# Padded key rows written by VectorE copies, and another order of VectorE's first instructions

## The edit

The one-hot rows of `k_split` are written by two VectorE copies, one for each buffer, that read `head_keys` with the window dimension broadcast; the 16 loads are gone, and with them SyncE's wait for `head_keys`. TensorE waits for the copy of its buffer in the first `shifted_scores` of each of blocks 0 and 1. VectorE's order changes: the two copies to `wqk0` come ahead of block 0's statistics, `clear_keys(0)` after `gn_apply(0, 0)`, `clear_keys(1)` after `attn_mask`, `pad_keys(0)` ahead of block 1's statistics, and `pad_keys(1)` last before the rounds.

```diff
-        kpad_loaded = sem("kpad_loaded")
+        kpad_set = sem("kpad_set")
...
                 load(lam_in[:, n, :], a, lam_loaded)
-            sp.wait_ge(kpad_step, 3)
-            for u in range(2):
-                for w in range(NW):
-                    load(k_split[u][KROWS:KROWS + MROWS, :, :, w, :].rearrange("p b h s -> p (b h) s"),
-                         head_keys[:, :, :, :].rearrange("p b h s -> p (b h) s"), kpad_loaded)
...
                 pe.wait_ge(max_packed, NP * (2 * k + u) + p + 1)
-                if is_first(k) and u == 0 and p == 0:
-                    pe.wait_ge(kpad_loaded, 16 * 2 * NW)
+                if is_first(k) and p == 0:
+                    pe.wait_ge(kpad_set, u + 1)
...
+            def pad_keys(u):
+                if u == 0:
+                    dve.wait_ge(kpad_step, 3)
+                dve.tensor_copy(k_split[u][KROWS:KROWS + MROWS, :, :, :, :].rearrange("p b h w s -> p (b h) w s"),
+                                head_keys[:, :, :, :].rearrange("p b h s -> p (b h) s").unsqueeze(2)
+                                .broadcast_to([MROWS, 2 * HP, NW, T])).then_inc(kpad_set, 1)
...
-            clear_keys(0)
+            dve.wait_ge(wqkv0_loaded, 32)
+            for s in range(2):
+                last = dve.tensor_copy(wqk0[:, s, :].rearrange("p (b d a) -> p b d a", b=2, d=HD),
+                                       wqkv0[:, s * C:(s + 1) * C].rearrange("p (a b d) -> p b d a", b=2, d=HD))
+            last.then_inc(wqk0_ready, 1)
             dve.wait_ge(pool_const, 19)
             gn_stats_of(0, 0)
             gn_spread_of(0, 0)
             gn_var_of(0, 0)
             dve.wait_ge(consts_ready, 6)
             gn_apply(0, 0)
-            clear_keys(1)
-            dve.wait_ge(wqkv0_loaded, 32)
-            for s in range(2):
-                last = dve.tensor_copy(wqk0[:, s, :]...
-            last.then_inc(wqk0_ready, 1)
+            clear_keys(0)
             dve.tensor_copy(ident_b[:, :], ident[:, :]).then_inc(ident_ready, 1)
             rest_of(0, 0, 0)
...
                 .then_inc(lam_keep_ready, 1)
+            pad_keys(0)
             gn_stats_of(0, 1)
...
             dve.wait_ge(setup_step, 6)
+            clear_keys(1)
             rest_of(0, 1, 0)
             rest_of(0, 1, 1)
+            pad_keys(1)
             schedule(dve, iteration)
```

More of the change, by code:

```diff
@@ L1404, in _ @@
             gn_apply(0, 0)
-            clear_keys(1)
-            dve.wait_ge(wqkv0_loaded, 32)
-            for s in range(2):
-                last = dve.tensor_copy(wqk0[:, s, :].rearrange("p (b d a) -> p b d a", b=2, d=HD),
-                                       wqkv0[:, s * C:(s + 1) * C].rearrange("p (a b d) -> p b d a", b=2, d=HD))
-            last.then_inc(wqk0_ready, 1)
+            clear_keys(0)
             dve.tensor_copy(ident_b[:, :], ident[:, :]).then_inc(ident_ready, 1)
```

## The computation

```
x = x + window_attention(group_norm(x))      # 8x8 windows: 64 tokens, 12 heads of 8 channels
    attn = softmax(q @ k.T * 8**-0.5);  out = (attn @ v) @ w_proj + b_proj
t = tokens(x)
t = t + linear_attention(layer_norm(t))      # feature maps of k and v, their 8x8 products masked
t = t + moe(layer_norm(t))                   # 4 experts 96 -> 384 -> 96, top 2 by softmax gate, gelu
```

## Baseline

| what | us |
|---|---|
| median of three timed runs | 737.28 |
| lowest and highest of them | 736.0, 740.52 |
| the profiled execution's own time | 735.28 |
| span of its instructions | 733.5 |
| TensorE busy in the span | 641.6 |
| VectorE busy | 550.7 |
| ScalarE busy | 462.7 |
| GpSimd busy | 134.8 |
| mean granted TensorE clock, share of full speed | 0.956 |

### Its profile

How to read it: one execution, slowest core, us unless ns; L and a number is a source line. 1 busy time by engine, 2 the same in 40 slices (tenths; PEclk the granted TensorE clock), 3 DMA queues, 4 the chain that set the end, 5 groups by cost and what they waited for, 6 DMA issues and landing times. The chain is left out here.

```text
span 733.5 us, 19810 instructions
## 1 busy us (share of the span) xinstructions
PE 641.6 (87%) x6885; PEld 489.1 (67%) x6885; DVE 550.7 (75%) x1364; ACT 462.7 (63%) x827; POOL 134.8 (18%) x178
## 2 busy tenths in 40 slices
PE   1558879988989899898988878999999999999996
PEld 0235656677667776677666666677777777777774
DVE  6334588788887877878787685697788888878885
ACT  1234556666766656665665526777777777777773
POOL 5111143221232213322231131000000000000100
PEclk9999989999999999999999958999999999999998
DMA  2465423454444443454433003122221122221120
GB/s 43 94 116 132 78 64 88 69 100 88 88 79 75 99 86 77 66 100 87 82 66 67 2 1 90 42 57 59 54 54 54 54 56 58 58 54 54 54 54 21
DMA packets 44236, 49.84 MB, mean 68 GB/s; under 512 B 29545, under 2 KB 39595, under 8 KB 42668
## 3 DMA queue, kind: packets, MB, share of 16 engines
q1 hardware_dynamic: 44204, 49.42, 31.7%
HBM read 36.09 MB, written 12.71 MB: 67 GB/s over the span
## 5 line engine op out<-in xcount | busy, mean ns | idle before, releaser
L1475 DVE TENSOR_TENSOR hidden_part<-hidden,hidden_part 128x512 fp32r<-128x512 f32 x192 | 139.7, 746 | 53.2 <-ACT hidden_part L1111 41.0
L1110 ACT ACTIVATE hidden<-ps 128x512 f32<-128x512 f32 x192 | 115.1, 600 | 62.5 <-PE ps L789 62.5
L1111 ACT ACTIVATE hidden_part<-ps 128x512 fp32r<-128x512 f32 x192 | 114.1, 594 | 0.0
L987 ACT ACTIVATE probs<-ps 128x768 f32<-128x768 f32 x64 | 51.9, 811 | 51.3 <-PE ps L680 51.3
L787 PE MATMUL ps<-in_part,up_part 97*128 97x512 f32 x192 | 78.8, 410 | 0.0
L787 PE MATMUL ps<-hidden_part,down_part 128*96 128x512 f32 x192 | 76.7, 400 | 1.7 <-DVE hidden_part L1475 1.7
L788 PE MATMUL ps<-in_part,up_part 97*128 97x512 f32 x192 | 76.6, 399 | 0.0
L789 PE MATMUL ps<-in_part,up_part 97*128 97x512 f32 x192 | 76.2, 397 | 0.0
L789 PE MATMUL ps<-hidden_part,down_part 128*96 128x512 f32 x192 | 75.9, 395 | 0.0
L788 PE MATMUL ps<-hidden_part,down_part 128*96 128x512 f32 x192 | 75.4, 392 | 0.0
L1184 DVE TENSOR_REDUCE neg_max<-ps 128x12 f32<-128x768 f32 x64 | 60.7, 949 | 8.3 <-PE ps L659 7.6
(11 more groups left out here) (162 smaller groups left out, 1272.6 us busy)
## 6 DMA issues: line engine op xcount, KB each, us to landing
mix_rows<-mix_dram SPq DMA_DIRECT2D x16, 768.0 KB, 4.9
parts_dram<-parts_room SPq DMA_DIRECT2D x32, 288.0 KB, 2.7
q_packed<-parts_dram SPq DMA_DIRECT2D x96, 96.0 KB
k_split<-parts_dram SPq DMA_DIRECT2D x192, 48.0 KB
x_in<-in_x SPq DMA_DIRECT2D x64, 48.0 KB, 2.7
out<-out_sb SPq DMA_DIRECT2D x64, 48.0 KB, 1.9
t_all<-in_L_ffn_w SPq DMA_DIRECT2D x2, 576.0 KB
k_split<-head_keys SPq DMA_DIRECT2D x16, 36.0 KB
```

Of the source, the lines that this page charges most:

```text
L987: act.activation(probs[p % 2][:, :, :].rearrange("p (b h) t -> p b (h t)", b=2), pT_ps, ACT.Exp, scale=SCALE).then_inc(probs_ready, 1)
L1110: act.activation(hidden[n % 4][:, :], up_ps[n % 4], ACT.Gelu).then_inc(hidden_ready, 1)
L1111: act.activation(hidden_parts[n % 4][0][:, :], up_ps[n % 4], ACT.Gelu).then_inc(hidden_part1, 1)
L1475: dve.tensor_tensor(hidden_parts[n % 4][1][:, :], hidden[n % 4][:, :], hidden_parts[n % 4][0][:, :].bitcast(F32), ALU.subtract).then_inc(h ...
```

## Measured

Faster: a run takes 0.83% less time than it did.

Over 20 runs each the changed kernel's median is 733.54 us, the kernel before's 739.06 (its 20 runs reach from 730.91 to 748.55, so the three runs known beforehand, median 737.28, lay a little low). The ratio is 0.9917, 95% interval 0.9889 to 0.9945: 6.1 us faster, between 4.1 and 8.2. (It compares fast runs alone, those within 1.5% of the fastest of their kernel, so it differs a little from the quotient of the two medians, 0.9925.) The forecast was 4.1 us faster and 733.2. The time lies in the range; the gain is half as large again as the sum said, though the interval just reaches down to the forecast, so the terms have to be looked at one by one.

The account below looks back on a forecast made before the run. TensorE sets the long-run pace, but the loop's start waits for packed loads, held by SyncE's queue and block 0's arithmetic. Scores 4.9 us earlier less 0.8 lost gives 4.1: 737.28 - 4.1 = 733.2 us, range 727.5 to 738.5.

Parts of the forecast that it names:

- The two chains: Before the loop: SyncE's queue, held by pad and weight loads, and the arithmetic to the last projection; packed loads end last.
- The order's own gain: VectorE before the loop: block 0's rest subtraction starts at 16.65 instead of 19.59, 2.95 us earlier.
- the 0.2 that I let arrive of 1.2 at gn_spread: Block 0's statistics on VectorE: of 1.2 us earlier start only 0.2 arrives, as small operations meet GpSimd's two selects.
- Third part to packed loads: SyncE, block 0: third part ready at 22.65, then 0.45 + 2.67 us until packed loads start at 25.8.
- the 2.67: SyncE: time from the end of the two stores' issues (27.99) to the packed loads' start, kept from the kernel before.
- The copies: VectorE: two copies taken at 2.6 us each, at 22.8 and 38.9; first hidden, second with nothing to spare.
- VectorE and GpSimd in each other's way: Before the first maxima: pad_keys(1) delays GpSimd's third parts, which delay the maxima's cast from 42.5 to 43.8; 0.8 us lost.
- The cover beside TensorE's second group: First round: TensorE's second group of scores (0.85 us) covers 0.5 us of the cast's wait.
- Rival (a): Block 1's packed loads become the bound, with 1 us of slack; gain 2 to 3 us, 734.8; chance 0.15.
- Rival (b): VectorE copies run an element at a time, 6.5 us each, delaying the first maxima by 1.9 us; 739.2; chance 0.10.
- Rival (c): TensorE's clock in the rounds: five more at full clock 726.6, three fewer 737.2; chance 0.07 faster, 0.06 slower.
- Rival (d): Larger gain, 6 us, from copies of 1.7 us and shorter packed loads: 731.3; chance counted in the forecast's 0.62.

Follow-up runs that it names:

- e1: Changed kernel's VectorE order alone, with the 16 pad loads kept on SyncE and no copies; ratio to before 0.9979.
- e2: Changed kernel with VectorE's old order: only the two copies in place of the 16 loads; ratio to before 0.9990.
- e4: Changed kernel with the copy for buffer 1 done four times, each waiting for the one before; ratio to before 0.9983.
- e3: New VectorE order, no copies; 16 pad loads kept, 8 behind the packed loads of each of blocks 0 and 1 (against e1); ratio to before 0.9965.
- e6: Changed kernel with the copy for buffer 0 done twice; one run, 739.24 us.
- e7: Changed kernel with GpSimd building head_keys after block 0's power operation; ratio to before 0.9929.
- e9: Changed kernel with GpSimd building head_keys right behind xh's ones-rows, and four other ones-rows after block 0's power operation; ratio to before 0.9910.
- e12: The changed kernel timed again, nothing altered, beside e9, e10 and e11; ratio to before 0.9856.
- e5: Changed kernel with pad_keys(1) moved between block 1's two rest subtractions; ratio to before 0.9907.
- e8: Changed kernel with the changes of e5 and e7 together; ratio to before 0.9877.
- e10: Changed kernel with clear_keys(1) ahead of block 1's statistics, pad_keys(0) ahead of its q subtraction, pad_keys(1) between its subtractions; ratio to before 0.9846.
- e11: Changed kernel with the changes of e9 and e10 together; ratio to before 0.9878.

## Looking back

### Why the prediction was right, and which terms were off

- **Mechanism.** The two chains, their order and the place of the start were as stated: weights issued early, first scores released by k_split's DMA, block 2 ahead by the same lead. e1 and e2 show both conditions separately. That the end comes earlier by the same lead is borne out by the 20 runs (6.1 us) and not by the profile, where the clock takes most of it.
- **The order's own gain (predicted 2.95 us, measured 4.04: rest at 15.55, not 16.65).** The mis-sized term is the 0.2 that I let arrive of 1.2 at gn_spread. It ended at 9.98 instead of 11.06, 1.08 earlier, since gn_spread slipped between the two selects; I had all three operations meet both. That is 0.87 of the 1.1; the other 0.23 is the way from xh to the rest subtraction, 3.20 us where I had 3.43. With x 0.4 to 0.5 us later (e4, e3) both selects do hold them and xh comes 0.9 later, which is the case that I had computed: the term has two values, and a shift of 0.4 us in a load chooses.
- **Third part to packed loads (predicted 3.12, measured 24.17 - 21.54 = 2.63).** The mis-sized term is the 2.67, which I took from two stores issued one behind the other: behind a second store that goes out alone, the packed loads begin 2.22 us after its issue has ended (21.95 to 24.17). Loads to scores: 14.84 predicted, 14.64 measured, a difference inside the scatter named above. These three together make the 6.69 instead of 4.9.
- **The copies (taken at 2.6 us, measured 1.75).** Both covered, as said. The second ends at 39.53, 0.17 us before the first maxima (39.70), which still wait for TensorE and not for VectorE. The estimate from the Trainium skill, VectorE: DVE Perf Modes, "Side-by-side: where the cycles go for N=2048 bf16", 1.8 us, was the better one.
- **VectorE and GpSimd in each other's way (predicted 0.8 us, measured 0.45).** The direction that no row of before showed is now shown: the third parts waited for the copy (3.49 us instead of 2.27), and the cast for them. In the changed kernel and in e6, e7, e9 and e12 the slow cast ends 0.03 us behind the third parts, wherever these end; in e5, e8, e10 and e11, where no copy lies in their way, it takes 0.17. The Trainium skill's SBUF — State Buffer, "Who interferes with whom", states it so, and the trace agrees in both directions (e4). The cover beside TensorE's second group was as computed (0.54 against 0.5); the wait was 0.97 us and not 1.3, since the copy ended 0.72 behind the first scores instead of 0.9, and the parts 2.13 behind the copy instead of 2.3.
- **Rival (a)** has begun: block 1's scores waited 0.22 us for their packed loads in the changed kernel, 1.38 in its repetition (e12), 2.26 in e8. The slack of 1 us that I had is gone; e10 and e11 have no such wait. What it costs the time no run shows. **Rival (b)** was off by the price; e4, where 8.79 us of copies ate the lead, shows that uncovered time there is lost, but its point of decision (5.55 us a copy) was not tested. **Rival (c)** describes the scatter that hides all this in one execution: from marker to 425 a granted clock of about 0.91 and 0.88. **Rival (d)**, a gain of 6 us, is what came, with its copies of 1.7 us, but not by its reasons: the packed loads were hardly shorter, and the larger part came from the statistics.
- **The sum.** 6.69 - 0.45 = 6.24 at the marker, 6.1 (4.1 to 8.2) in time; predicted 4.1. That the median (733.54) came out at the forecast (733.2) is luck: the kernel before measures 739.06 over 20 runs and not 737.28, and this hides nearly all of the gain that the sum had left out.

### What to carry to other kernels

Ahead of a loop, look for the start that needs two things, and move both: the queue's place and the data's time were worth 2.5 and 0 us alone and 6.2 together. Put one-time work of an engine into its named waits, one wait for each piece, and check that a second engine which shares something with it isn't working there. Where a change is under 1% and TensorE's clock wanders, judge it by a marker ahead of the wandering and by many runs, not by the end of one profile.

### What was not expected of the hardware

- A stall of VectorE beside GpSimd is counted in the length of its instruction and not as idle time. gn_sq (96x2, two inputs in SBUF) waited for GpSimd's selects (0.88 us instead of 0.16). xh, one input and two scalars, was held by GpSimd's memsets too, which only write: 1.23 us beside memsets of one row (e9), 1.78 beside the memset of head_keys and a select (e7), 0.73 alone.
- VectorE's memset of 96x3072 f32 holds GpSimd too: two selects that took 1.94 us took 5.09 around it (e7), though the second had begun 0.6 us before it.
- TensorE's projections ahead of the marker take 2.02 us for two, the lower level, and 1.10 later, the higher. The rise came at 58 us in the changed kernel's profile (58.09 above) and only near 89 in the one of before. In e2 it came at 61.81 and in e5, whose order differs little from the changed kernel's, already by 54.65, in e6 and e7 only after 80, so I can't put it down to the change. The profile's clock column reads 1.00 through the whole stretch before the rise, also where the matmuls take the lower level's time.
- Of 8 small loads behind the packed loads seven were issued in 0.78 to 0.97 us each, like the 16 before, but the sixth took 3.67 us (e3).
